# Second pair's front loads asked for during the first pair; adapter on TensorE one tile after the other

## The diff under test

SyncE's requests are put in another order. x2 gets a buffer of its own (`x2`), and the gathered rows of tile 1 too. The six kinds of adapter loads of the second pair are asked for after `adapt_ready` of the first pair, its category weights after `f8_ready`, with a signal of their own, and the gathers after the transposes of the same tile in the first pair. On TensorE one tile's transposes, bottleneck product and adapter products are issued before those of the other tile; the bias rows of two blocks are one product of 512 columns, and these and the identity products stand ahead of the wait for the bottleneck.

```diff
--- before.py
+++ after.py
@@ -213,9 +213,6 @@
                 self.pool_wt = unit(7, 2).rearrange("p (b n) -> p b n", b=BT)
                 self.x1_rows, self.pooled, self.pooled_rows = rows(9), chunks(20, 2), rows(11)
 
-                self.picked = [rows(5), rows(7)] if u else \
-                    [spare[:, 13 * 1024 + k * 1024:][:, 0:1024].rearrange("p (s d) -> p s d", s=NS) for k in (0, 1)]
-
                 self.bottle, self.adapt_y = unit(2), rows(3)
                 self.attn_in, self.scaled_in = rows(5), rows(7)
                 self.int_rows = unit(9).bitcast(BF16).rearrange("p (s d) -> p s d", s=NS)
@@ -248,6 +245,9 @@
                 self.adapt_bu = own[0:1, 3072:3584].rearrange("p (b d) -> p b d", b=BT)
                 self.adapt_bd = own[:, 3584:3584 + BT]
                 self.cat_b = own[:, 3586:3586 + BT * DC].rearrange("p (b c) -> p b c", b=BT)
+                self.x2 = part(4096, 1024, "p (c n) -> p c n", c=DC)
+                picks_at = [6 * 1024 + k * 6 * 1024 for k in (0, 1)] if u else [13 * 1024, 14 * 1024]
+                self.picked = [spare[:, at:at + 1024].rearrange("p (s d) -> p s d", s=NS) for at in picks_at]
 
             def sm(self, at, n, p=P):
                 return self.small[0:p, at:at + n]
@@ -430,7 +430,8 @@
         slot_out_ready = signal("slot_out_ready", 2, before=1)
 
         x2_in = [further(ffn_in[u], PAIRS, 16) for u in (0, 1)]
-        own_in = [signal(f"own_in_{u}", 8 * BT * 16) for u in (0, 1)]
+        own_in = [signal(f"own_in_{u}", 6 * BT * 16) for u in (0, 1)]
+        cat_in = [further(rows_got[u], PAIRS, 2 * BT * 16) for u in (0, 1)]
         out_stored = [further(x2_stored[u], PAIRS, 16) for u in (0, 1)]
         gathered = [further(scattered[u], PAIRS, 2 * NS * 16) for u in (0, 1)]
         picked_sum = signal("picked_sum")
@@ -618,35 +619,47 @@
                 sp.wait_ge(slot_stored[p].sem, slot_stored[p].at(SLOT_PAIRS, 0))
             sp.wait_ge(ids_in.sem, 16)
             sp.dma_start(g_rows, dram["g_rows"]).then_inc(g_rows_in.sem, 16)
-            with sp.Fori(0, PAIRS) as t:
+
+            def own(dst, name, who, pattern, sig, to=None):
+                src = dram[name][bass.ds(who, 1)].rearrange(pattern)
+                sp.dma_start(dst, src if to is None else src.broadcast_to(to)).then_inc(sig.sem, 16)
+
+            def adapter_in(t, u):
+                s = streams[u]
+                fetch(s.x2, x2_dram, t * 2 + u, x2_in[u])
+                for b in range(BT):
+                    who = sp.value_load(ids_row[0:1, bass.ds((t * 2 + u) * BT + b, 1)])
+                    own(s.adapt_down[:, b, :, :], "down_w", who, "a p c n -> (a p) c n", own_in[u])
+                    own(s.adapt_bd[:, b:b + 1], "down_b", who, "a p n -> (a p) n", own_in[u])
+                    own(s.adapt_up[:, b, :], "up_w", who, "a p n -> (a p) n", own_in[u])
+                    own(s.adapt_bu[:, b, :], "up_b", who, "a b d -> (a b) d", own_in[u])
+                    own(s.adapt_rows[:, 0, b, :], "ln_g", who, "a b d -> (a b) d", own_in[u], [P, D])
+                    own(s.adapt_rows[:, 1, b, :], "ln_b", who, "a b d -> (a b) d", own_in[u], [P, D])
+
+            def cat_weights_in(t, u):
+                s = streams[u]
+                for b in range(BT):
+                    who = sp.value_load(ids_row[0:1, bass.ds(B + (t * 2 + u) * BT + b, 1)])
+                    own(s.cat_w[:, b, :, :], "cat_w", who, "a p c n -> (a p) c n", cat_in[u])
+                    own(s.cat_b[:, b, :], "cat_b", who, "a p c -> (a p) c", cat_in[u])
+
+            for u in (0, 1):
+                adapter_in(0, u)
+            for u in (0, 1):
+                cat_weights_in(0, u)
+            for t in range(1, PAIRS):
                 for u in (0, 1):
-                    s = streams[u]
-                    first = (t * 2 + u) * BT
-                    who = sp.value_load(ids_row[0:1, bass.ds(first, 1)])
-
-                    sp.wait_ge(out_ready.sem, out_ready.at(t, 0, u))
-                    fetch(s.x, x2_dram, t * 2 + u, x2_in[u])
-                    for b in range(BT):
-
-                        if b:
-                            who = sp.value_load(ids_row[0:1, bass.ds(first + b, 1)])
-
-                        def own(dst, name, pattern, to=None):
-                            src = dram[name][bass.ds(who, 1)].rearrange(pattern)
-                            sp.dma_start(dst, src if to is None else src.broadcast_to(to)).then_inc(own_in[u].sem, 16)
-
-                        own(s.adapt_down[:, b, :, :], "down_w", "a p c n -> (a p) c n")
-                        own(s.adapt_up[:, b, :], "up_w", "a p n -> (a p) n")
-                        own(s.adapt_bd[:, b:b + 1], "down_b", "a p n -> (a p) n")
-                        own(s.adapt_bu[:, b, :], "up_b", "a b d -> (a b) d")
-                        own(s.adapt_rows[:, 0, b, :], "ln_g", "a b d -> (a b) d", [P, D])
-                        own(s.adapt_rows[:, 1, b, :], "ln_b", "a b d -> (a b) d", [P, D])
-                        who = sp.value_load(ids_row[0:1, bass.ds(first + b + B, 1)])
-                        own(s.cat_w[:, b, :, :], "cat_w", "a p c n -> (a p) c n")
-                        own(s.cat_b[:, b, :], "cat_b", "a p c -> (a p) c")
+                    sp.wait_ge(adapt_ready.sem, adapt_ready.at(t - 1, 1, u))
+                    adapter_in(t, u)
                 for u in (0, 1):
-                    sp.wait_ge(out_ready.sem, out_ready.at(t, 1, u))
-                    keep(out, t * 2 + u, streams[u].out_t, out_stored[u])
+                    sp.wait_ge(f8_ready.sem, f8_ready.at(t - 1, 1, u))
+                    cat_weights_in(t, u)
+                for u in (0, 1):
+                    sp.wait_ge(out_ready.sem, out_ready.at(t - 1, 1, u))
+                    keep(out, (t - 1) * 2 + u, streams[u].out_t, out_stored[u])
+            for u in (0, 1):
+                sp.wait_ge(out_ready.sem, out_ready.at(PAIRS - 1, 1, u))
+                keep(out, (PAIRS - 1) * 2 + u, streams[u].out_t, out_stored[u])
             for u in (0, 1):
                 sp.wait_ge(out_stored[u].sem, out_stored[u].at(PAIRS, 0))
 
@@ -677,12 +690,8 @@
                 pool.wait_ge(slot_stored[p].sem, slot_stored[p].at(SLOT_PAIRS, 0))
             for t in range(TILES):
                 u = t % 2
-                if t == 2:
-
-                    pool.wait_ge(pe_picked_t.sem, pe_picked_t.at(0, 1, 0))
-                if t == 3:
-
-                    pool.wait_ge(out_ready.sem, out_ready.at(0, 1, 1))
+                if t >= 2:
+                    pool.wait_ge(pe_picked_t.sem, pe_picked_t.at(t // 2 - 1, 1, u))
                 for c in range(2):
                     for k in range(NS):
                         at = bass.IndirectOffsetOnAxis(ap=slots[:, c, t * NS + k:t * NS + k + 1], axis=0)
@@ -1475,7 +1484,7 @@
                                      picked_sum if end else None, wait=end)
                     dve.wait_ge(pe_picked_t.sem, pe_picked_t.at(t, 1, u))
                     dve.wait_ge(x2_in[u].sem, x2_in[u].at(t, 16))
-                    step(t, v.tensor_tensor(s.x, s.x, s.bank(0, 2), ALU.add), x2_whole)
+                    step(t, v.tensor_tensor(s.x, s.x2, s.bank(0, 2), ALU.add), x2_whole)
 
             def adapter(t):
                 for u, s in enumerate(streams):
@@ -1487,7 +1496,7 @@
                     for k in range(NS):
                         step(t, v.tensor_scalar(s.attn_in[:, k, :], s.token_banks(1)[:, k, :], s.stat[:, k, 0:1],
                                                 s.sm(4 + k, 1), ALU.subtract, ALU.mult), wait=k == NS - 1)
-                    dve.wait_ge(own_in[u].sem, own_in[u].at(t, 8 * BT * 16))
+                    dve.wait_ge(own_in[u].sem, own_in[u].at(t, 6 * BT * 16))
                     for k, op in ((0, ALU.mult), (1, ALU.add)):
                         for b in range(BT):
                             mine = s.attn_in[:, 2 * b:2 * b + 2, :]
@@ -1938,38 +1947,32 @@
                     slot_turn(i, k + 1)
                 slot_down(i, k - 1)
 
-            def picked(t):
-                for u, s in enumerate(streams):
-
-                    pe.wait_ge(out_ready.sem, out_ready.at(t, 0, u))
+            def adapter(t):
+                for u, s in enumerate(streams):
+
                     pe.wait_ge(picked_sum.sem, picked_sum.at(t, 1, u))
                     for c in range(DC):
                         for k in range(NS):
                             ins = nc.tensor.transpose(s.bank(c)[:, k * P:(k + 1) * P],
                                                       s.picked[0][:, k, c * P:(c + 1) * P], w["ident"][:, :])
                     ins.then_inc(pe_picked_t.sem, 1)
-
-            def adapter(t):
-                for u, s in enumerate(streams):
                     pe.wait_ge(x2_whole.sem, x2_whole.at(t, 1, u))
-                    pe.wait_ge(own_in[u].sem, own_in[u].at(t, 8 * BT * 16))
+                    pe.wait_ge(own_in[u].sem, own_in[u].at(t, 6 * BT * 16))
                     for b in range(BT):
```

(22 more changed lines are left out.)

## The program it belongs to

```python
# x: 8 batches x 256 tokens x 256 features
x = x + scan_attention(condition(x))
x = x + expert_ffn(pooled(x))          # two routed experts a token, and a shared one

# the adapter: own weights for each batch, picked by itok_B_0_6
Wd, bd = down_w[profile_ids], down_b[profile_ids][:, None]
Wu, bu = up_w[profile_ids], up_b[profile_ids][:, None]
g, b = ln_g[profile_ids][:, None], ln_b[profile_ids][:, None]
z = relu(einsum('bsh,bhk->bsk', hidden, Wd) + bd)
y = hidden + einsum('bsk,bkh->bsh', z, Wu) + bu
mu = mean(y, axis=-1)
var = mean(square(y - mu), axis=-1)
adapted = (y - mu) * rsqrt(var + EPS) * g + b

x = x + quantized_attention(adapted)   # 16 heads, causal
# category weights, picked by itok_B_0_63, then a product with fp8 values
x = x + fp8_product(einsum('bsd,bdh->bsh', x, W[cat_ids]) + b[cat_ids][:, None])
```

## The kernel as it stood

| what | value |
|---|---|
| median of 3 runs | 1416.47 us (1414.18 to 1418.56) |
| profiled execution, its own time | 1411.14 us |
| profiled execution, span | 1409.3 us |
| mean granted TensorE clock | 0.857 of full speed |
| PE (TensorE matmul) busy | 1064.2 us, 76% |
| DVE (VectorE) busy | 787.4 us, 56% |
| ACT (ScalarE) busy | 505.1 us, 36% |
| POOL (GpSimd) busy | 69.2 us, 5% |
| DMA traffic | 73.71 MB, mean 52 GB/s |

### One profiled run, no edit

The page is one execution under the profiler, slowest core; times in us unless marked ns, Lnnn a source line. Parts: engine busy times, 40 slices in busy tenths (PEclk is TensorE's granted clock), DMA queues, the critical chain, the costliest instruction groups (busy, mean ns, idle before and its releaser), DMA issues. The chain is left out here.

```text
span 1409.3 us, 16121 instructions
## 1 busy us (share of the span) xinstructions
PE 1064.2 (76%) x4990; PEld 616.6 (44%) x4991; DVE 787.4 (56%) x1486; ACT 505.1 (36%) x916; POOL 69.2 (5%) x77
## 2 busy tenths in 40 slices
PE   4986968699869686799899999824589753368955
PEld 1772323368523134444466666513256422235632
DVE  4866994738379935433222222225956572685566
ACT  2216771331358603111122222202168710227861
POOL 0000000000000000242000000060000002000000
PEclk9997986799879877899999999957789966678986
DMA  6000000160500000661111111170000006000000
GB/s 220 1 0 1 0 0 0 60 209 1 224 1 0 1 15 35 259 240 64 54 47 45 45 45 45 35 222 1 0 2 2 1 7 174 1 0 1 2 1 30
DMA packets 39046, 73.71 MB, mean 52 GB/s; under 512 B 7673, under 2 KB 28194, under 8 KB 37442
## 3 DMA queue, kind: packets, MB, share of 16 engines
q1 hardware_dynamic: 29426, 51.37, 10.8%
q0 software_dynamic: 3792, 16.26, 3.1%
q10 hardware_dynamic: 5760, 5.25, 1.1%
HBM read 47.68 MB, written 25.17 MB: 52 GB/s over the span
## 5 line engine op out<-in xcount | busy, mean ns | idle before, releaser
L1677 PE MATMUL psum<-expert_w,arena 128*128 x640 | 222.1, 490 | 3.8 <-DVE arena L1458 2.3
L1677 PEld LDWEIGHTS psum<-expert_w,arena 128*128 128x128 f32 x640 | 116.2, 192 | 53.5 <-issue 45.1
L1449 DVE SCALAR_TENSOR_TENSOR arena<-arena,psum 128x512 f32<-128x512 f32 x40 | 27.5, 688 | 132.2 <-ACT arena L858 132.2
L1978 PE MATMUL psum<-ident_b,arena 128*128 128x128 bf16 x64 | 8.2, 308 | 98.5 <-DVE arena L983 76.4
L1677 PE MATMUL psum<-arena,expert_w 128*128 128x512 f32 (+1 forms) x176 | 70.6, 560 | 6.3 <-DVE arena L1622 3.8
L913 ACT ACTIVATE arena<-psum,small_a 128x128 f32<-128x128 f32 (+1 forms) x128 | 53.9, 421 | 16.1 <-DVE small_a L1575 9.0
L868 ACT ACTIVATE arena<-psum 128x256 f32<-128x256 f32 x40 | 15.4, 385 | 121.6 <-PE psum L1677 121.6
L689 POOL DMA_INDIRECT expert_w<-slot_out_scratch,slots x32 | 32.8, 1024 | 494.9 <-DMA slot_out_scratch<-arena 267.7
L913 ACT ACTIVATE expert_w<-psum,small_b 128x128 f32<-128x128 f32 (+1 forms) x128 | 53.9, 421 | 7.3 <-ACT expert_w L921 3.7
L1677 PE MATMUL psum<-arena,w_in 128*128 128x512 f32 (+1 forms) x72 | 41.9, 718 | 15.3 <-DVE arena L1253 15.3
L1677 PEld LDWEIGHTS psum<-arena,expert_w 128*128 128x128 f32 x176 | 35.2, 203 | 40.1 <-issue 31.0
(11 more groups left out here) (533 smaller groups left out, 2222.8 us busy)
## 6 DMA issues: line engine op xcount, KB each, us to landing
expert_w<-in_expert_w POOLq DMA_DIRECT2D x5, 1536.0 KB, 13.2
expert_w<-in_expert_w SPq DMA_DIRECT2D x4, 1536.0 KB, 18.0
slot_in_scratch<-expert_w SPq DMA_DIRECT2D x1, 5120.0 KB, 17.4
arena<-slot_in_scratch SPq DMA_DIRECT2D x40, 128.0 KB, 2.0
slot_out_scratch<-arena ACTq DMA_DIRECT2D x40, 128.0 KB, 1.7
x_scratch<-arena SPq DMA_DIRECT2D x6, 512.0 KB, 2.7
arena<-x_scratch SPq DMA_DIRECT2D x6, 512.0 KB, 4.6
arena<-pooled_scratch SPq DMA_DIRECT2D x4, 512.0 KB, 3.7
```

What stands on the lines that cost most here:

```text
L1449: v.scalar_tensor_tensor(slot_h[q], slot_h[q], 1.0, psum[:, q, :], ALU.add, ALU.mult) \
L1677: ins = mm(dst, lhs, rhs, start=k == 0, stop=k == len(pairs) - 1)
L1978: ins = nc.tensor.transpose(s.bank_b(c, 1)[:, 0, k * P:(k + 1) * P], rows[:, k, c * P:(c + 1) * P], ident_b[:, :])
```

## Expected

Both fronts were taken to lie ahead of the attention's DVE chain, which has no slack: 1416.5 - 9.7 (second front) - 5.4 (first front) = 1401.4 us. Predicted 1401.5 us, range 1394 to 1409.

## On the chip

New time over old: 0.9848, so faster.

The changed kernel took 1394.26 us (median; 1390.07 to 1397.51), the kernel before in the same comparison 1415.33 us. The ratio is 0.9848, 95% interval 0.9814 to 0.9881. The time predicted was 1401.5 us, a gain of 15.0 us; the measured gain is 21.1 us, and by the interval of the ratio it lies between 17 and 26 us.

A forecast was written before the change was run, and what follows sets the result against it.

The forecast's parts named there:

- in the second front everything waits for loads: Second pair's front: loads are asked for only after the first pair ends; tile 1's statistics move to near 1198, gain 9.7 us.
- in the first front tile 0 fills the gap while tile 1's rows are gathered: First pair's front: tile 0's bottleneck and adapter fill TensorE's idle time, about 938 to 949; gain 5.4 us.
- both gains count in full: Both fronts lie ahead of the attention's DVE chain, which has no slack, so 9.7 and 5.4 us count whole.
- The way to the other side: Fronts: TensorE's spread-out work never reaches 2.4 GHz, four adapters cost up to 6.4 us more each; about 1422 us, slower 0.03.

The follow-up runs named there:

- single bias rows: Changed kernel with a tile's bias rows put in by four products of 256 columns, not two of 512; 1397.66 us, ratio 0.9884 to the kernel before.
- idle time filled: Changed kernel with 20 further unread 128x512 products on TensorE ahead of the wait for tile 0's sums in each front; 1394.52 us, ratio 0.9859.

## Looking back

### Why the direction was right and the gain of the first front too small

**The main cause.** The kernel is 21 us faster because the fronts of the two pairs of tiles, the work from the gather to the adapter ahead of each attention, got shorter in the profiled executions: the first from 51.9 to 42.4 us, the second from 45.0 to 35.3. Each has its own cause. In the second front x2, the adapter's loads and tile 1's gather are no longer waited for, as they are asked for during the first pair: with the loads and buffers changed alone, and TensorE's code as before, the second front was 35.8 us long and the kernel took 0.9940 of the time before. In the first front TensorE takes tile 0 through its adapter while tile 1's rows are still gathered, with the products in a shorter order: with TensorE's code changed alone, and the loads as before, the first front was 42.7 us long and the kernel took 0.9925. The order of the tiles needs the new order inside a tile. With the new loads and one tile after the other, but the products inside a tile as before, the first front was 60.4 us long and the kernel took 1.0035. No run has the new order inside a tile with the old order of the tiles; an estimate from the 6.8 and 5.6 us that a tile's products take at the full clock is 2.4 us for both tiles, so most of the 9.2 us should belong to the overlap with the gather.

**The prediction that in the second front everything waits for loads: right, 9.7 us forecast, 9.6 measured**, but the number is luck, as two errors cancel. From the start of its transposes tile 0 was to be through its adapter in 14.4 us; it took 16.6 (1165.48 to 1182.04). I had allowed 1 us for a low clock behind the bottleneck product, and the granted clock was 0.54 over the stretch, with 3.78 us each for bias rows and identity products, where tile 1 took 1.98 and 2.05. Tile 1 was to take 12.2 us and took 10.1.

**The prediction that in the first front tile 0 fills the gap while tile 1's rows are gathered: right, but 5.4 us forecast and 9.5 measured.** This is the step that failed, and it failed in its sizes, of the adapter's products above all. They were put at 6.4 us a tile, the 6.8 of before less one overhead, and 1 us more for tile 0; they took 5.6 us in both tiles. Before, a block's identity, bias and `adapt_up` products alternated:

```profile
954.61 0.61 PE L1967 MATMUL psum<-ident,arena 128*128 128x128 f32 x4
...
955.14 0.69 PE L1969 MATMUL psum<-expert_w,ones 1*128 1x256 f32 x2
...
955.77 0.70 PE L1971 MATMUL psum<-expert_w,arena 128*128 128x256 f32 x2
...
956.30 0.61 PE L1967 MATMUL psum<-ident,arena 128*128 128x128 f32 x4
```

A block takes 1.69 us so, at the full clock, and four take 6.8. Put together by kind, the bias rows, identity and `adapt_up` products of a tile take 2.0, 1.9 and 1.7 us, as the starts at 944.92, 946.91, 948.80 and 950.53 us in the changed kernel show. The width of the bias product is not the reason: four rows of 256 columns in a group took 1.99 us, two of 512 took 1.98. The other sizes: tile 1's transposes were put at 1.94 us, as in the rows of before, where they ran at half the clock; right behind tile 0's products they took 1.04. Its bottleneck took 1.99 us and not 2.3. From the start of its transposes tile 0 took 12.8 us where 14.4 were forecast, and tile 1 took 10.1 and not 12.2; 0.4 us more came ahead of tile 0's transposes. Together that is the 4.1 us that were missing. The price of the transposes came from a row at the half clock, and that of the adapter from an order of products that the change gives up.

**The prediction that both gains count in full: right.** From the fronts to the end of each pair the changed kernel took 197.6 and 200.9 us, before 197.7 and 201.1. The moved loads (0.09 of the DMA engines in the first pair's attention) disturbed nothing there; with the loads changed alone the first of these stretches took 200.1 us in the profiled execution, for which no run shows a reason.

**The way to the other side** that the prediction named was that TensorE's work, spread out, never reaches 2.4 GHz, at about 1422 us. In the changed kernel it did not happen, but it is real and near: with the same loads and order of tiles and the products inside a tile as before, behind the wait and block by block, the clock rose for 2.4 us and then stayed at 0.50 to the end of both fronts, and the kernel took 1419.34 us, ratio 1.0035 (1.0001 to 1.0069). So the loads and the order of the tiles lose all that the change gives if the order inside a tile stays; what saves it is that bias rows and identity products cover the wait for the ReLU and that products of a kind stand together. With the wait moved ahead of all products, but these in groups, the fronts were 6.1 and 3.6 us longer and the ratio was 0.9932. The remaining 12 and 11 us come only where block-by-block products and the pauses stand together. Block by block without the pauses, as with the loads changed alone, ran at 0.94 over the 18.2 us of the second front's bottleneck and adapter products. Why the clock falls in the one case and not in the other is not settled. The Trainium skill, "TensorE: Matmul & The Clock Gate", section "HAM oscillation — how this bites in real kernels", describes a kernel whose TensorE falls back to half the clock at each wait for a DMA and pays for it in every step of its loop. The traces here agree that the loss comes back in every front, but not in how it comes: the clock was at 0.50 for 29.6 us at a stretch, with TensorE busy for 27.1 of them and no wait for a DMA between.

The range of 1394 to 1409 us allowed 7.5 us to either side. The error lay on the side of shorter products, and the median of 1394.26 us is at its very edge.

### What to carry to other kernels

When an order of work is changed, price each product at the clock and beside the neighbours that it will have, not at those of the row that shows it: here the same transposes took 1.94 and 1.04 us and the same identity products 2.05 and 3.78. Give TensorE something that does not depend on the result it would wait for (here bias rows and identity products ahead of the ReLU), since with a pause of 1.1 us in each of two tiles the fronts were 3.6 and 6.1 us longer. Where two parts of a change act on different waits, run each alone: loads alone gave 2.1 and 9.2 us in the two fronts, TensorE's code alone 9.2 and 2.7, and both together 9.5 and 9.6, in each front hardly more than the better of the two.

### What the runs showed of the hardware that was not expected

- TensorE's granted clock falls while it is busy. With block-by-block products behind the wait it was 0.96 for 2.40 us (2.35 busy) and 0.50 for the next 11.80 (10.49 busy), and stayed there to the end of the front. With the products in groups, and single bias rows or idle time filled, it was 0.66 over 5.00 us of which TensorE was busy for all 5.00.
- Equal code may run at either level: tile 0's bias rows took 2.06 us in the first front and 3.78 in the second of one execution.
- The order of the same products costs time at the full clock: 1.69 us a block alternating, 1.40 (5.6 by four) in groups. Whether it is the change between kinds, or that alternating products add to the same place one after the other, no run separates. Cutting the bias rows into more products does not cost time: 1.99 us for four of 256 columns and 1.98 for two of 512.
